# A fourth seven-product piece in the first pair, and more pieces whose low part is made by a DMA

### What does this kernel compute?

```python
def _layernorm(x, axis=-1, eps=1e-05):
    m = jnp.mean(x, axis=axis, keepdims=True)
    v = jnp.var(x, axis=axis, keepdims=True)
    return (x - m) / jnp.sqrt(v + eps)

def reference(x, adj, L0_gnn_t, L0_gnn_weight):     # x 4096x256, adj 4096x4096, weight 256x256
    support = x @ weight
    return _layernorm(x + (1.0 - ts) * support + ts * (adj @ support))
```

### What was edited?

Piece 12 of the first pair becomes a seven-product piece. Pieces 13 and 15 of the first pair become carried, and each is cast on ScalarE within the cast of the piece in front of it (12, 14). Piece 1 of the later pairs becomes carried too, and ScalarE casts it directly after piece 0, ahead of what follows at k = 0. TensorE waits for both halves of a carried piece 15 at once.

```diff
-SEVEN = ((9, 11, 14), (3, 5, 6, 8, 9, 11, 12, 14), (3, 5, 6, 8, 9, 11, 12, 14), (3, 5, 6, 8, 9, 11, 12))
-CARRIED = ((), (2, 4), (2, 4), (2, 4))
+SEVEN = ((9, 11, 12, 14), (3, 5, 6, 8, 9, 11, 12, 14), (3, 5, 6, 8, 9, 11, 12, 14), (3, 5, 6, 8, 9, 11, 12))
+CARRIED = ((13, 15), (1, 2, 4), (1, 2, 4), (1, 2, 4))

+def ahead(q, k):
+
+    return q == 0 and k in CARRIED[0] and k - 1 in SEVEN[0]

@@ order() @@
-            if q > 0 and k == Z_AT + 1:
+            if ahead(q, k):
+                hi[q, k] = hi[q, k - 1] - 2
+            elif ahead(q, k + 1):
+                hi[q, k], n_hi = n_hi + 1, n_hi
+            elif q > 0 and k == Z_AT + 1:
                 hi[q, k], n_hi = n_hi, n_hi + 2
@@ ScalarE, high(q, k) @@
                 nc.scalar.activation(adj_hi[:, s, A11:A22 + 1, :], adj_raw[:, n % RAW, A11:A22 + 1, :],
                                      ACT.Copy).then_inc(hi_made, 1)
+                if ahead(q, k + 1):
+                    high(q, k + 1)
                 act.wait_ge(sums_made, SUMS[q, k])
@@ ScalarE, the loop @@
-                    if q > 0 and k == Z_AT:
+                    if q > 0 and k == 0:
                         high(q, k)
                         high(q, k + 1)
+                    elif q > 0 and k == Z_AT:
+                        high(q, k + 1)
                         z_high(q - 1)
-                    elif (q == 0 or k != Z_AT + 1) and (q < PAIRS - 1 or k != LAST + 1):
+                    elif (q == 0 or k != Z_AT + 1) and (q < PAIRS - 1 or k != LAST + 1) and not ahead(q, k):
                         high(q, k)
@@ VectorE, low(q, k) @@
-                        dve.wait_ge(hi_made, HI[q, k] - 2 + i)
+                        dve.wait_ge(hi_made, HI[q, k] - 2 + i - (i == 0 and ahead(q, k + 1)))
@@ TensorE, aggregate(q, k) @@
                     pe.wait_ge(carried_landed[k][0], carries(q, k) * 16)
-                    plain(q, k, (A11, A22))
+                    if k < PIECES - 1:
+                        plain(q, k, (A11, A22))
                     pe.wait_ge(carried_landed[k][1], carries(q, k) * 16)
-                    plain(q, k, (A21, A12)).then_inc(used, 1)
+                    plain(q, k, (A21, A12) if k < PIECES - 1 else BY_TILE).then_inc(used, 1)
```

More of the change, by code:

```diff
@@ L231, in gnn_resnorm @@
         minus_hi_made = sem("minus_hi_made")
-        carried_landed = {k: [sem(f"carried_landed{k}_{i}") for i in range(2)] for k in CARRIED[1]}
+        carried_landed = {k: [sem(f"carried_landed{k}_{i}") for i in range(2)] for k in CARRIED[0] + CARRIED[1]}
         banks_free = sem("banks_free")
```

### What does the profiler show before the change?

The page is one execution under the profiler, slowest core; times in us unless marked ns, Lnnn a source line. Parts: engine busy times, 40 slices in busy tenths (PEclk is TensorE's granted clock), DMA queues, the critical chain, the costliest instruction groups (busy, mean ns, idle before and its releaser), DMA issues.

```text
span 366.0 us, 4395 instructions
## 1 busy us (share of the span) xinstructions
PE 359.0 (98%) x1696; PEld 301.0 (82%) x1696; DVE 337.3 (92%) x413; ACT 221.0 (60%) x218; POOL 10.7 (3%) x16
## 2 busy tenths in 40 slices
PE   8999999999999999999999999999999999999993
PEld 6888888888898888888888888888889888888892
DVE  4799999987999999998997999999998999999886
ACT  5768468383683677456656368765476367848012
POOL 0000000000210000000101000000011000000000
PEclk9999999999999999999999999999999999999999
DMA  7999788635879978693398996964487997845002
GB/s 226 394 405 403 251 324 321 231 112 234 225 244 278 381 279 316 213 360 117 121 223 201 348 383 251 342 250 178 143 203 257 256 381 282 341 135 213 1 2 115
DMA packets 21812, 90.98 MB, mean 249 GB/s; under 512 B 2464, under 2 KB 3744, under 8 KB 13856
## 3 DMA queue, kind: packets, MB, share of 16 engines
q1 hardware_dynamic: 18912, 79.96, 58.0%
q0 software_dynamic: 1728, 6.29, 9.8%
q10 hardware_dynamic: 1152, 4.46, 3.2%
HBM read 80.22 MB, written 4.19 MB: 231 GB/s over the span
## 4 chain that ended last, share of the span: by engine, by line
PE 98%; DVE 1%; issue 0%; DVEq 0%; ACT 0%; ACTq 0%
PE banks L891 86%; PE banks L979 6%; PE banks L940 4%; PE banks L885 1%; PE banks L924 1%; PE banks L1036 0%; DVE rows_x L857 0%; DVE stats L726 0%; DVE rows_x L829 0%; DVE last_std L871 0%; DVEq L150 0%; ACT last_half_std L553 0%; DVE idle L761 0%; DVE last_moments L862 0%; DVE last_rstd L875 0%
## 5 line engine op out<-in xcount | busy, mean ns | idle before, releaser
L891 PE MATMUL banks<-adj_lo,x_hi 128*128 128x512 f32 (+1 forms) x373 | 142.6, 382 | 0.0
L891 PE MATMUL banks<-adj_hi,x_hi 128*128 128x512 f32 (+1 forms) x373 | 142.6, 382 | 0.0
L891 PE MATMUL banks<-adj_hi,x_lo 128*128 128x512 f32 (+1 forms) x370 | 141.4, 382 | 0.0
L891 PEld LDWEIGHTS banks<-adj_lo,x_hi 128*128 128x128 f32 x373 | 70.1, 188 | 13.5
L891 PEld LDWEIGHTS banks<-adj_hi,x_hi 128*128 128x128 f32 x373 | 70.1, 188 | 13.5
L891 PEld LDWEIGHTS banks<-adj_hi,x_lo 128*128 128x128 f32 x370 | 69.6, 188 | 13.6
L420 ACT ACTIVATE adj_hi<-adj_raw 128x2048 fp32r<-128x2048 f32 x33 | 62.4, 1906 | 15.0 <-PE banks L891 8.7
L431 ACT ACTIVATE adj_hi<-adj_raw 128x1024 fp32r<-128x1024 f32 x26 | 27.6, 1063 | 59.6 <-DVE adj_raw L581 59.6
L628 DVE TENSOR_TENSOR adj_lo<-adj_raw,adj_hi 128x1024 fp32r<-128x1024 f32 x52 | 61.3, 1220 | 0.5
L622 DVE TENSOR_TENSOR adj_lo<-adj_raw,adj_hi 128x2048 fp32r<-128x2048 f32 x25 | 56.9, 2287 | 2.5 <-ACT adj_hi L420 2.1
L632 DVE TENSOR_TENSOR sum_lo<-adj_sum,sum_hi 128x1536 fp32r<-128x1536 f32 x26 | 45.7, 1756 | 1.8
(11 more groups left out here) (111 smaller groups left out, 390.0 us busy)
## 6 DMA issues: line engine op xcount, KB each, us to landing
adj_raw<-adj_cols SPq DMA_DIRECT2D x59, 1024.0 KB, 5.8
rows_x<-x_pieces SPq DMA_DIRECT2D x31, 256.0 KB, 5.5
adj_lo<-adj_raw POOLq DMA_DIRECT2D x12, 512.0 KB, 5.7
z<-x_cols SPq DMA_DIRECT2D x16, 256.0 KB, 7.1
out<-rows_x ACTq DMA_DIRECT2D x3, 1024.0 KB, 4.1
adj_raw<-adj_cols SPq DMA_DIRECT2D x11, 256.0 KB, 6.2
adj_raw<-adj_cols SPq DMA_DIRECT2D x4, 512.0 KB, 9.3
out<-rows_x ACTq DMA_DIRECT2D x1, 768.0 KB, 3.3
```

Of the source, the lines that this page charges most:

```text
L891: mm = nc.tensor.matmul(ps, xp, ap, start=(first and i == 0), stop=(last and i == 2))
```

### How fast was the old version?

| | |
|---|---|
| time, median of 3 | 367.69 us |
| time of the profiled execution | 367.82 us |
| its span | 366.0 us |
| granted TensorE clock | 0.999 |
| PE / DVE / ACT busy | 98% / 92% / 60% |
| chain that ended last | PE 98%, DVE 1% |
| ACT cast `adj_hi` whole (L420), x33 | 1906 ns each |
| ACT casts `adj_hi` of halves (L428, L431), x26 each | 1050, 1063 ns |
| ACT cast `sum_hi` (L436) x26 | 1472 ns |
| DVE `adj_lo` whole (L622) x25, of half a piece (L628) x52 | 2287, 1220 ns |
| DVE `sum_lo` (L632) x26 | 1756 ns |
| DVE `form_sums` (L575, L578, L581) x26 | 1219, 692, 692 ns |
| `adj_raw` loads of 1024 KB, issue to landing (median) | 5.8 us |
| `adj_lo` DMA of 512 KB by GpSimd, x12 | 5.7 us |

### What did the forecast say?

TensorE was taken to bound the kernel (98% of the chain). A 6.0 us stall less 0.68 us saved gave +5.3, put at +4.8 us for somewhat quicker transfers and queues: 372.5 us, range 367.5 to 375.0.

### What happened to the run time?

Slower: a run takes 7.1% more time than it did.

The kernel takes 394.96 us (393.05 to 397.53, 6 runs) against 367.64 us: a ratio of 1.0711 (95% interval 1.0648 to 1.0774). The ratio is the mean over runs taken in pairs, so it is not the quotient of the two medians, 1.0743. The kernel is 27.3 us slower, where 4.9 were forecast and the range ended at 375.0.

What follows compares the result with a forecast made beforehand.

Steps and rivals of the forecast that it cites:

- the order on ScalarE: Start of the second pair: the bank copy, before at 85.40 us on idle ScalarE, afterwards stands behind piece 1's whole cast.
- TensorE bounds the kernel: Whole kernel: TensorE is 98% of the chain, with no wait around the change and a matmul every 0.227 us.
- a seven-product piece saves 3 x 0.227 = 0.68 us: Piece 12, first pair: 21 matmuls are issued instead of 24, saving 0.68 us, all of it on the path.
- Taking low parts off VectorE brings nothing by itself: VectorE gives up some low parts, but TensorE does not wait for it, so no time is gained by that.
- The copy that frees the banks queues behind the cast of piece 1 on ScalarE and stalls TensorE for 6.0 us: Start of second pair: bank copied by 92.4 us, banks free at 95.9, TensorE ready at 89.9, a stall of 6.0.
- the load of piece 1: Before the second pair: sent at 83.4 us instead of 79.22, after two row tiles' worth of x, landed at 88.
- The price as a whole, +4.8 us: Whole kernel: stall of 6.0 less 0.68 saved is +5.3 us, put at +4.8 for somewhat quicker transfers and queues: 372.5 us.
- The chain: End of first pair to second: piece 14's forms, casts, low part of x, piece 1's load and cast, bank copy, free banks.
- the forms of piece 14: End of first pair: ready for ScalarE at 72.2 us instead of 67.84, pushed by piece 12's sums and longer low part.
- the low part of x: End of first pair, tiles 30 and 31: starts at 81.9 us, ends at 82.5 instead of 78.34; SyncE waits for it.
- the banks came free: Start of second pair: banks free at 95.9 us, 3.5 us after the bank copy, instead of 89.39 before.
- Only the first boundary was priced: The forecast's only stall was at the start of the second pair, 6.0 us; it gave later pairs no term.

### Why was the prediction wrong?

The main cause of the 27.3 us is the five more carried pieces, whose low part a DMA by GpSimd makes by adding the raw piece to the negated high part: with all carried transfers cut to an eighth the changed kernel took 378.94 instead of 394.96 us, and with full-size plain copies in their place 381.23 us. Both runs altered all 11 carried pieces and not the five new ones alone; the six of the kernel before cost TensorE no wait there. The second cause, with a share of its own only once the first is gone, is the order on ScalarE: with the short transfers and that order put back as well the kernel took 371.04 us.

An adding DMA holds the 16 DMA engines for 5.7 us per 1 MB piece (15.9% of 393.0 us for 11 pieces), a plain load for 2.8 us per piece of that size (54.3% of 393.0 us for 79.96 MB, some 76 such pieces). That lengthens its own landing (median 7.1 us, up to 13.5) and the loads beside it: the load of piece 15 in the first pair, sent at 67.48 us, was cast at 77.58, 10.1 us later; with the short transfers it was sent at 67.66 and its cast began at 73.63 with no wait. (The median of all the loads rose from 5.8 to 7.0 us, but is a poor measure: with only the order on ScalarE put back it was 6.1, at nearly the same time of the kernel.) It hurts where the ring of buffers leaves no slack: at the end of the first pair and at the start of the later ones.

- *TensorE bounds the kernel, and a seven-product piece saves 3 x 0.227 = 0.68 us.* The bound and the pace were right, and by them TensorE passes piece 12 earlier. But the saving was lost in waits that followed within two pieces: with the fourth seven-product piece and the carried pieces 13 and 15 alone the kernel took 376.49 us, 8.4 us more than before. It shows only with both causes taken away, short transfers and the old order, where TensorE begins the first projection at 100.88 instead of 101.52 us; by the second, at 189.19 instead of 188.90, it is used up.
- *Taking low parts off VectorE brings nothing by itself.* Right: VectorE's busy time fell from 337.3 to 330.8 us, and TensorE waited for it before only once, 1.2 us at the very start.
- *The copy that frees the banks queues behind the cast of piece 1 on ScalarE and stalls TensorE for 6.0 us.* The mechanism was right: in the changed kernel TensorE waits 4.15 us there, and with short carried transfers it is the only stall left, 8.0 us with the banks free at 97.97 us, followed by the lower clock; moving the copy ahead of the cast as well brought 378.94 down to 371.04 us. Its size was off by the load of piece 1, for which the forecast allowed 4.6 us although the median before was 5.8: with the short transfers it was sent at 83.0 us and cast at 90.30, 7.3 us later, with four loads of x beside it.
- *The price as a whole, +4.8 us, one stall less the saving, "taking transfers and queues as somewhat quicker".* This is the step that failed. The sum held a single chain and gave the carried DMAs themselves no time at all, though they took 12 us from issue to use at piece 13, and transfers came out slower, not quicker. The chain held up to the forms of piece 14, ready for ScalarE at 72.22 us (forecast 72.2). Then the load of piece 15 came late by 3.8 us of ScalarE's idle time, and the low part of x ended at 86.1 us (forecast 82.5); the load of piece 1 took 6.3 us to its cast (87.29 to 93.56) instead of 4.6, and the banks came free at 101.2 (forecast 95.9). TensorE itself stood still at pieces 13, 14 and 15 (0.98, 0.99 and 1.96 us) and reached the second pair at 97.15 instead of 89.9 us.
- *Only the first boundary was priced.* A projection is the product with the weight, one for each pair. From the second to the third 9 us more are lost (TensorE's lag behind the kernel before grows from 14.8 to 24.0 us), most of it in the third pair. Piece 3's load starts a piece later, since pieces 1 and 2 take four places of the ring ahead of it instead of three, and then lands 9.2 us after its place is free, beside the carried DMA of piece 2 and the next load; with short transfers it takes 5.2 us and nothing waits over half a microsecond. The late place alone cost nothing that this trace shows; late place and slow transfer together did.
- *No term for the clock.* With the waits the granted clock falls to 1.2 of 2.4 GHz, for 3.4 and 6.8 us at the first boundary and 3.4 us at the second, with matmuls 0.427 us apart instead of 0.227; that is 4.3 us lost at the first boundary alone. Trainium skill, "TensorE: Matmul & The Clock Gate", section "Part 1: The HAM clock gate", says that the clock has just these two levels and that idleness sends it to the lower; the granted clock of this case agrees: in the changed kernel the stretches with matmuls 0.427 us apart came in or right after waits of TensorE, though not every wait brought one.
- *The order on ScalarE is not the main cause.* With the copy put ahead of the cast and nothing else changed the kernel took 393.77 us, no clear difference from 394.96: TensorE is then 7.7 us earlier at the first projection (107.41 instead of 115.08 us) and arrives at pieces whose carried DMA isn't there (12.4 us of waits for them in all instead of 6.8), so that at the last projection only 0.6 us is left of it (375.99 instead of 376.57). With the carried transfers short the same move is worth 7.9 us of the whole time.

Trainium skill, "DMA: Bandwidth & Descriptors", section "Anatomy of one DMA — SWDGE (gpsimd) path", fits the time of a DMA issued by GpSimd as 2.0 us + bytes / 436e3; for 512 KB that is an estimate of 3.2 us. The plain copies agree with 3.4 us; the accumulating ones, at 7.1 us (4.6 at the least), don't, and the measurement decides.

### What carries over to other kernels?

Work moved to the DMA engines isn't free because they look 70% busy on average: price an accumulating transfer by the share of the 16 engines its queue already shows (here 9.8% of 366.0 us for six pieces of 1 MB in the profile before, so 6.0 us a piece, against 2.8 us for a load of that size), and ask what loads run beside it. Where each buffer is freed by the last use of another, check the tightest place in every pair, not the first one. And when a fix of the visible wait changes nothing, look at what TensorE waits for instead, and where: moving the bank copy alone won 7.7 us at the first boundary and lost them again later, and only together with short carried transfers did it show in the time.

### What did the runs show of the hardware?

- A DMA within SBUF that adds to its destination took twice the DMA time of one that overwrites it: 15.9% of 393.0 us (62.5 us) against 7.7% of 379.2 us (29.2 us) for the same 3168 packets and 11.54 MB; landing 7.1 against 3.4 us (medians).
- Waits of TensorE of 1 to 2 us, three in twelve microseconds (0.98, 0.99 and 1.96 us, at 78.29, 83.66 and 89.85), were followed by a stretch of 3.4 us at the lower clock. A wait of 2.8 us at 130.13 in the kernel with only the bank copy moved was followed by one too, one of 2.9 us at 214.79 in the same run by none. With the bank copy moved and the carried transfers cut to an eighth, where TensorE has no such wait, the mean granted clock was 0.998.
